# Two layer norms of the tokens folded into one pass, and GpSimd's loads issued later

### What is the reference?

```python
def _layernorm(x, axis=-1, eps=1e-05):          # outer
    m = jnp.mean(x, axis=axis, keepdims=True)
    v = jnp.var(x, axis=axis, keepdims=True)
    return (x - m) / jnp.sqrt(v + eps)

def _layernorm(x, g, b):                        # inside the cross attention
    m = jnp.mean(x, axis=-1, keepdims=True)
    v = jnp.var(x, axis=-1, keepdims=True)
    return (x - m) * jax.lax.rsqrt(v + LN_EPS) * g + b

xn = _layernorm(x, ln_g, ln_b)     # x here is already the outer layer norm of the tokens
q = (xn @ q_w + q_b).reshape(B, T, H, dh)
...
x = x + _L0_xattn_ref(_layernorm(x, axis=-1), ctx_768, ...)
x = x + _L0_attn_ref(_layernorm(x, axis=-1), ...)
x = x + _L0_ffn_ref(_layernorm(x, axis=-1), ...)
```

### What was edited?

The second norm's mean is zero and its variance is v/(v+eps), so that both norms together are (x - m) times (v(1+eps) + eps²) to the power -0.5. The second round of statistics, powers and normalisations goes; the first half is normalised before the statistics of the second half; the transposes wait for the first normalisation. In GpSimd's program the powers of the tokens and of the first two contexts are placed ahead of the seven loads, of the fill of `decay` with zeros and of the store of it.

```diff
# GpSimd
             pool.dma_start(v_w_sb[:, :, :], v_w.rearrange("(c p) n -> p c n", p=P)).then_inc(kvw_loaded, 16)
 
+            def rstd(dst, src, n, rows, ready, done, count):
+                pool.wait_ge(ready, count)
+                pool.tensor_tensor(dst, src, neghalf[0:rows, 0:n], ALU.pow).then_inc(done, 1)
...
+            token_rstd(0, 1)
+            token_rstd(1, 2)
+            rstd(last_rstd[:, :], last_var[:, :], 1, B, lvar_ready, lrstd_ready, 1)
...
+            context_rstd(0, 0)
+            context_rstd(1, 1)
+
             pool.dma_start(gate_sb[:, :, :], gate_w.rearrange("(c p) n -> p c n", p=P)).then_inc(ssm_loaded, 16)
             pool.dma_start(Wd_sb, Wd.rearrange("(c p) n -> p c n", p=P)).then_inc(ssm_loaded, 16)
...
             pool.dma_start(xs_dram[T * K:SLOTS, :].rearrange("(p r) d -> p (r d)", p=P),
                            decay.rearrange("p n t -> p (n t)")).then_inc(over_zeroed, 16)
-            def rstd(dst, src, n, rows, ready, done, count):
...
-            token_rstd(0, 1)
-            token_rstd(1, 2)
-            token_rstd(0, 3)
-            token_rstd(1, 4)
-            rstd(last_rstd[:, :], last_var[:, :], 1, B, lvar_ready, lrstd_ready, 1)
...
-            context_rstd(0, 0)
-            context_rstd(1, 1)
+
             pool.wait_ge(lT_ready, 1)
             last_column(0, 0)
# VectorE
                 dve.wait_ge(xa_done, n * TT // 2)
-                dve.tensor_scalar_add(var8[:, tiles], mv8[:, tiles, 1], EPS).then_inc(xvar_ready, 1)
+
+                dve.tensor_scalar(var8[:, tiles], mv8[:, tiles, 1], 1.0 + EPS, EPS * EPS, ALU.mult, ALU.add).then_inc(xvar_ready, 1)
...
             for half in range(2):
                 dve.wait_ge(x_loaded[half], 16)
                 token_stats(x_sb, half, half + 1)
+                if half == 0:
+                    token_normalise(x_sb, 0, 1)
             dve.wait_ge(parT_done, 1)
             dve.tensor_copy(par[:, :], R0[:, 0:NPAR]).then_inc(par_ready, 1)
-            token_normalise(x_sb, 0, 1)
-            dve.wait_ge(z_ready, TT // 2)
-            token_stats(norm_tok, 0, 3)
             token_normalise(x_sb, 1, 2)
-            token_normalise(norm_tok, 0, 3)
-            dve.wait_ge(z_ready, TT)
-            token_stats(norm_tok, 1, 4)
-            token_normalise(norm_tok, 1, 4)
             dve.wait_ge(last_loaded, 16)
# TensorE
                 for i in range(HALVES[half].start, HALVES[half].stop):
-                    pe.wait_ge(z_ready, TT + i + 1)
+                    pe.wait_ge(z_ready, i + 1)
                     at_least(pe, xT_evac, i - 1)
```

More of the change, by code:

```diff
@@ L599, in _, with token_rstd, context_rstd, last_column @@
             pool.dma_start(v_w_sb[:, :, :], v_w.rearrange("(c p) n -> p c n", p=P)).then_inc(kvw_loaded, 16)
+            def rstd(dst, src, n, rows, ready, done, count):
+                pool.wait_ge(ready, count)
+                pool.tensor_tensor(dst, src, neghalf[0:rows, 0:n], ALU.pow).then_inc(done, 1)
+            def token_rstd(half, n):
+                rstd(rstd8[:, HALVES[half]], var8[:, HALVES[half]], TT // 2, P, xvar_ready, xrstd_ready, n)
+            token_rstd(0, 1)
+            token_rstd(1, 2)
+            rstd(last_rstd[:, :], last_var[:, :], 1, B, lvar_ready, lrstd_ready, 1)
+            def context_rstd(b, p):
+                rstd(crstd[:, p, :], cvar[:, p, :], NT, P, cvar_ready, crstd_ready, b + 1)
+            def last_column(b, p):
+                at_least(pool, v_done, (b - 1) * NT)
+                pool.tensor_copy(ctxT[:, p, :, NM:N], lastT[:, :, bass.ds(b, 1)]).then_inc(cT_last, 1)
+            context_rstd(0, 0)
+            context_rstd(1, 1)
             pool.dma_start(gate_sb[:, :, :], gate_w.rearrange("(c p) n -> p c n", p=P)).then_inc(ssm_loaded, 16)
```

### What did one profiled run look like?

How to read it: one execution, slowest core, us unless ns; L and a number is a source line. 1 busy time by engine, 2 the same in 40 slices (tenths; PEclk the granted TensorE clock), 3 DMA queues, 4 the chain that set the end, 5 groups by cost and what they waited for, 6 DMA issues and landing times.

```text
span 1377.4 us, 20259 instructions
## 1 busy us (share of the span) xinstructions
PE 1237.8 (90%) x6638; PEld 973.2 (71%) x6639; DVE 931.5 (68%) x1407; ACT 722.5 (52%) x1736; POOL 92.6 (7%) x143
## 2 busy tenths in 40 slices
PE   2999998989899898989948999999999999999980
PEld 1467776767677676767834446698998989889870
DVE  7232339989898998989898982345466554566663
ACT  2245558668576767767664621244445444454550
POOL 5000000000000000000000004000000000000005
PEclk9999999999999999999977999999999999999995
DMA  6011020110302011020132006335465554656736
GB/s 226 2 46 36 17 89 27 61 44 15 100 15 88 25 46 57 14 88 17 62 116 73 0 1 237 93 111 179 137 207 172 169 171 146 195 175 217 226 118 197
DMA packets 153819, 138.16 MB, mean 100 GB/s; under 512 B 25138, under 2 KB 126820, under 8 KB 151588
## 3 DMA queue, kind: packets, MB, share of 16 engines
q1 hardware_dynamic: 150148, 125.22, 28.9%
q0 software_dynamic: 3616, 12.23, 2.6%
HBM read 122.54 MB, written 12.78 MB: 98 GB/s over the span
## 4 chain that ended last, share of the span: by engine, by line
PE 80%; DVE 10%; issue 4%; ACT 3%; POOL 2%; DMA 1%; DVEq 0%; POOLq 0%; ACTq 0%; SPq 0%
PE K L1373 12%; PE K L1381 12%; PE T L1554 10%; PE K L1554 10%; PE S L1562 8%; PE S L1391 4%; PE Y L1418 3%; PE S L1444 3%; PE R L1487 2%; PE K L1327 2%; PE Y L1562 2%; PE T L1435 2%; DVE work L799 2%; PE K L1435 2%; PE T L1359 2%
## 5 line engine op out<-in xcount | busy, mean ns | idle before, releaser
L1025 DVE TENSOR_TENSOR w_part<-ffn,w_part 128x1536 fp32r<-128x1536 f32 x91 | 159.8, 1756 | 91.0 <-ACT w_part L1277 90.5
L1373 PE MATMUL K<-work 128*128 128x257 f32 x768 | 179.8, 391 | 0.0
L1381 PE MATMUL K<-work 128*128 128x512 f32 x384 | 170.1, 593 | 0.0
L1166 ACT ACTIVATE work<-work 128x124 f32<-128x124 f32 x512 | 157.7, 391 | 18.4 <-DVE work L805 12.8
L1373 PEld LDWEIGHTS K<-work 128*128 128x128 f32 x768 | 146.6, 197 | 24.2 <-ACT work L1129 3.4
L1554 PE MATMUL T<-xgT,w_part 128*128 128x256 f32 (+1 forms) x1056 | 155.9, 297 | 3.3 <-DVE xgT L1031 3.3
L1554 PEld LDWEIGHTS T<-xgT,w_part 128*128 128x128 f32 x1056 | 148.6, 189 | 14.4 <-issue 6.1
L1554 PE MATMUL K<-xgT,w_part 128*128 128x256 f32 (+1 forms) x1056 | 155.2, 296 | 0.0
L1277 ACT CAST w_part<-ffn 128x1536 fp32r<-128x1536 f32 x91 | 134.1, 1475 | 27.7 <-PE Y L1562 27.3
L1554 PEld LDWEIGHTS K<-xgT,w_part 128*128 128x128 f32 x1056 | 145.8, 190 | 0.0
L805 DVE TENSOR_TENSOR_SCAN work<-work 128x2048 f32<-128x2048 f32 x32 | 141.4, 4419 | 0.9 <-ACT work L1166 0.3
(11 more groups left out here) (189 smaller groups left out, 1768.6 us busy)
## 6 DMA issues: line engine op xcount, KB each, us to landing
ffn<-in_L_ffn_Wg SPq DMA_DIRECT2D x91, 256.0 KB, 2.9
ffn<-in_L_ffn_Wu SPq DMA_DIRECT2D x91, 256.0 KB, 3.2
ffn<-in_L_ffn_Wd SPq DMA_DIRECT2D x91, 256.0 KB, 3.7
work<-bc_scratch SPq DMA_DIRECT2D x16, 1024.0 KB, 4.8
work<-in_ctx SPq DMA_DIRECT2D x32, 384.0 KB, 3.5
ffn<-slot_rows SPq DMA_DIRECT2D x9, 768.0 KB, 4.5
slot_outs<-y_out SPq DMA_DIRECT2D x8, 512.0 KB, 3.4
x_sb<-in_x SPq DMA_DIRECT2D x2, 1024.0 KB, 7.0
```

What stands on the lines that cost most here:

```text
L1025: dve.tensor_tensor(w_part[:, c % WS, 1, :, :], w_raw[:, c % WS, :, :], w_part[:, c % WS, 0, :, :], ALU.subtract).then_inc(w_low, 1)
L1166: act.activation(later(decay[:, n, :]), later(dt[:, m, :]), ACT.Exp, scale=A_sb[:, m, n:n + 1]).then_inc(decay_ready, 1)
L1373: ins = mm(KV[m % 2][:, 0:N], k_w_sb[:, c, m * P:(m + 1) * P], ctxT[:, p, c, 0:N], start=(c == 0), stop=(c == CB - 1))
L1381: ins = mm(KV[n % 2][:, :], ctxT[:, p, c, n * P:(n + 1) * P], v_w_sb[:, c, :], start=(c == 0), stop=(c == CB - 1))
```

### How long did it take before?

| what | us |
|---|---|
| median of three runs | 1380.95 (1379.22 to 1381.45) |
| the profiled execution, its own time | 1379.18 |
| its span in the trace | 1377.4 |
| TensorE busy | 1237.8 (90%) |
| VectorE busy | 931.5 (68%) |
| ScalarE busy | 722.5 (52%) |
| GpSimd busy | 92.6 (7%) |
| GpSimd issues the load of `v_w` (L599) | 5.52, 0.78 long |
| first transpose of the loop's context (L1359) on TensorE | 68.10 |

### Faster or slower?

The kernel now needs 0.6% less time.

The changed kernel took 1371.74 us, median of four runs (1371.02 to 1372.81), against 1380.09 us (1379.19 to 1381.45) for the kernel before in its four runs: 8.35 us less, ratio 0.994 with a 95% interval of 0.9927 to 0.9952. The profiled execution took 1371.44 us, with a span of 1369.6. The prediction started from 1380.95 us, the median of the three runs there were; the fourth run brought it to 1380.09.

The account below looks back on a forecast made before the run. TensorE was taken to bound the kernel, with a serial GpSimd, VectorE and ScalarE chain setting the queries' start. Starting ScalarE 7.3 us earlier gave 1380.95 - 7 = 1374; predicted 1373.9 us, range 1370.8 to 1377.0.

Parts of the forecast that it names:

- The main cause: Before the first projection: a serial chain through GpSimd, VectorE and ScalarE sets the queries' start; ScalarE begins 7.3 us earlier.
- The start of the factor: On GpSimd: the first factor can be asked for at about 9.6 us; one power takes about 1.1, so 10.7.
- What releases ScalarE: Before the queries: ScalarE needs the parameters, so begins at about 16.1 us, not when the first transpose is ready.
- The query weights and the later loads: Prologue DMA: weights land at 17.0 us, out of the way; later loads and zeroing by 45, before 61, costing nothing.
- The second half: Second half of the tokens: its saved passes are hidden behind the first queries.
- The first queries: First query matmuls: 16.78 us against 13.95 for the second; the 2.8 us stay, though an earlier rise could return part.
- The sum: Whole kernel: 1380.95 - 7 = 1374 us, with 1373.9 predicted.
- The other side: Mid-kernel: a throttled stretch some 25 us longer loses all 7 us, about 1381.5; chances: same 0.08, slower 0.02.

### Why was the prediction right, and where a size was off?

- **The main cause.** The time fell because the chain to the first query matmuls got shorter at two places, and all behind it runs TensorE nearly without gaps. The queries started at 21.68 us in place of 29.25, 7.57 us sooner, and the repeat of the changed kernel was 7.57 us faster in the median (1372.48 against 1380.05). With the norms folded and GpSimd's order left as before the queries started 3.52 us sooner (1376.55 us); with only GpSimd's loads, fill and store moved behind the powers, 2.29 us sooner (1378.58 us). The two make 5.81 of 7.57. The 1.8 us between are no gift of the pair. They come from a third edit, which the kernel with the norms folded also holds: the first half is normalised ahead of the second half's statistics. With GpSimd's old order VectorE then stood idle for the factor from 10.40 to 14.84 with those statistics still to do, and ScalarE waited about 3.3 us for the parameters behind them (16.6 to 19.89). Folding with the statistics first and GpSimd's old order would have gained 6.9 us, an estimate from the first normalisation there (14.84) and the 7.55 us from normalisation to queries measured with the statistics first; no run did it. With the 2.29 of the moved loads that makes 9.15, and folding, moved loads and statistics first together measured 9.28. So the two savings would simply add up. The early normalisation took 1.3 us back in the changed kernel, whose repeat measured 8.00 (in these last two traces 0.28 and 0.44 us come from tokens that landed sooner).
- **The start of the factor.** It was forecast that the power could begin at about 9.6 and end at 10.7; it ran from 9.72 to 10.78. Right.
- **What releases ScalarE.** It was forecast that ScalarE would start at about 16.1, held by the parameters and not by the transpose. It started at 15.86, on the copy of the parameters. With both halves' statistics and the copy put first again, it started at 14.15 on a transpose, and the queries 1.28 us sooner, which shows the forecast wait. That median was 1371.72 against 1372.48 us for the changed kernel; the intervals overlap, but among runs of like mean granted clock it was 1.8 us lower (0.966, two runs each) and 1.2 us lower (0.962, three each).
- **The query weights and the later loads.** They were forecast to stand in nobody's way. The weights landed at 16.6 us, the zeros at 34.5, and the loop's first transpose came at 61.05. Right; with the loads issued only from 31.8 us on, they still held up nothing.
- **The second half.** Its saved passes were forecast to be hidden behind the first queries. From the end of the first queries to the start of the second took 7.29 us before (46.03 to 53.32) and 7.30 in the repeat of the changed kernel (38.23 to 45.53). Right.
- **The first queries.** They were forecast to keep their 16.8 us, as a slow start. The first trace had 15.61, the repeat 16.98, the others 16.5 to 16.7: the length is that of before within the spread. The short one is a shorter slow start: its weight loads are about 0.85 us apart until 25.1 us and 0.43 from there on; in the repeat they are 0.85 apart until 27.3. In the first trace TensorE had been busy 2.23 us of the stretch from 11 to 17 us and 2.18 of that from 17 to 21.6. The Trainium skill, "TensorE: Matmul & The Clock Gate", Part 1, says that the array starts at half rate when it has been idle, that activity releases it, and that the number of slow matmuls varies between runs of one kernel; these traces agree, 15.61 against 16.98 us for the same program.
- **The sum.** The forecast value was 2.2 us too high. Of that, 0.86 is the starting time, 1380.95 us from three runs where four gave 1380.09. The rest is the gain, forecast at 7 us (7.3 worked out, then rounded down), where the pair of medians gave 8.35; this is the term that was mis-sized. Of the 1.35 us between them, 0.3 is the rounding and 0.3 is in the start of the queries: 7.57 for 7.3. VectorE's variance and parameter copy became shorter (0.17 and 0.19 us for 0.43 and 0.35), as GpSimd no longer filled its buffer with zeros beside them, and from the second statistics to ScalarE's start took 3.2 us in place of the 3.4 assumed. The remaining 0.8 us is no property of the change that the runs could show: the same kernel measured again gained 7.57 us in the median, and 7.7 and 7.6 among runs of like granted clock. In the traces, a dip of the granted clock to 0.62 over 4.5 us took 1.7 us back in one trace of the changed kernel and was absent from the other, and the length of the end varied by 1.7 us.
- **The other side.** It was said that a throttled stretch some 25 us longer could eat the whole gain. It did not come: the throttled stretch moved with the work and stayed as it was (granted clock 0.72 over 690 to 750 us before, and 0.72 over 682 to 742 in both traces of the changed kernel), and at the experts' last matmuls these were still 6.56 and 7.71 us ahead. A small loss of this sort is in the first of them: from 598 to 623 us the granted clock was 0.88 and then 0.84, and the offset fell from 7.04 to 6.44; in the repeat, with 0.99 and 0.85, it kept its 7.7 (before, 0.98 and 0.87).

### What carries over to other kernels?

Read a prologue as one chain across engines and ask at each step which of two is later: the data, or the place in the queue of the engine that is to work on it. Here a tiny power of 1.05 us ran 4 us later than it could (13.73 for 9.72), behind seven load issues, a fill and a store that nobody needed for another 35 us or more. After such a repair look at what releases the next engine now: here it was a small copy of parameters, put behind 3 us of statistics that it doesn't depend on. And when an experiment takes out one edit of several, ask what else is left in it: the kernel with the norms folded and GpSimd's old order gained only 3.5 us, because it also kept a reordering that costs most when the factor comes late.

### What did the runs show of the hardware?

- **VectorE's small operations take longer while GpSimd works.** The variance operation on 128x4 elements took 0.17 us with GpSimd idle, and much longer amid its load issues or its fill. In the kernel with the norms folded and GpSimd's old order (timeline: start, length, engine, line, instruction):

```profile
8.69 0.38 DVE L690 BATCH_NORM_AGGREGATE mv<-stats 128x2 f32<-128x6 f32 x4
9.10 1.30 DVE L693 TENSOR_SCALAR var<-mv 128x4 f32<-128x4 f32 x1
9.25 0.78 POOL L605 DMA_DIRECT2D work<-in_L_attn_A_log  x1
9.99 0.56 POOL L606 DMA_DIRECT2D work<-in_L_attn_bb  x1
```

  and in the kernel before:

```profile
9.44 0.96 DVE L692 TENSOR_SCALAR var<-mv 128x4 f32<-128x4 f32 x1
...
11.03 1.83 POOL L609 MEMSET work<- 128x2048 f32 x1
12.45 0.43 DVE L692 TENSOR_SCALAR var<-mv 128x4 f32<-128x4 f32 x1
```

  The two amid the load issues end at 10.40, though they start 0.34 us apart, which points to GpSimd's issues as what set the end; the one beside the fill ends at 12.88, and the fill at 12.86. The aggregates kept their 0.38 us. The Trainium skill, "SBUF — State Buffer", section "Who interferes with whom", says that VectorE's tensor_scalar in a two-port mode and GpSimd share one pair of ports, which the first to start holds for its whole instruction. The row beside the fill agrees, as it ends with the fill. The two amid the load issues agree in that they are stretched, but they end 0.37 us after one issue (10.03) and within the next (9.99 to 10.55); that the ports are the cause was not isolated.
- **The granted clock can fall in one execution of a program and not in another.** It read 0.62 over 41.8 to 46.3 us in one trace, between stretches at 1.00, and 1.00 in the other; the six matmuls there took 4.39 and 2.69 us. TensorE had been busy 2.29 us of the 4.3 us just before, and 2.28 in the other trace.
- **The granted clock does not show the slow start of the queries.** In the first trace of the changed kernel it reads 1.00 from 21.60 to 25.00 us, where the weight loads of the queries stand 0.85 us apart, and not 0.43 as later.
